# Transposing k and x1 by DMA, and projecting v one half of its features at a time

**Profiler page.** One profiled execution on the slowest core, in us unless ns is written; L12 is line 12 of the kernel. 1 busy time (PEld: TensorE's weight loads), 2 busy tenths in 40 slices (PEclk: granted clock), 3 DMA queues, 4 the chain that ended last, 5 costly groups with the idle time before them and its releaser, 6 DMA issues.

```text
span 1581.0 us, 23465 instructions; the slowest of 8 cores (1576.5 to 1581.0 us)
## 1 busy us (share of the span) xinstructions
PE 1549.6 (98%) x9154; PEld 726.8 (46%) x9154; DVE 429.1 (27%) x801; ACT 376.0 (24%) x581; POOL 175.8 (11%) x159
## 2 busy tenths in 40 slices
PE   5899999999999999999999999999999999999997
PEld 2344555545554554444444444444444444444443
DVE  1334434344444432122112112212112111212111
ACT  1132332323222243121112113112112112112111
POOL 2122222321211120010000000000000000000001
PEclk9999999999999999999999999999999999999999
DMA  9968776763311372511011011011012002002001
GB/s 141 174 136 161 145 143 131 151 124 94 105 55 54 101 247 94 180 67 40 1 67 41 1 60 47 1 41 67 1 40 68 0 21 87 1 8 74 0 1 54
DMA packets 38891, 119.49 MB, mean 76 GB/s; under 512 B 3840, under 2 KB 3840, under 8 KB 37760
## 3 DMA queue, kind: packets, MB, share of 16 engines
q1 hardware_dynamic: 28992, 81.81, 15.3%
q0 software_dynamic: 9792, 36.18, 14.7%
HBM read 120.59 MB, written 48.23 MB: 107 GB/s over the span
## 4 chain that ended last, share of the span: by engine, by line
PE 96%; DMA 3%; POOL 1%; ACT 0%; issue 0%; DVE 0%; POOLq 0%; DVEq 0%; ACTq 0%
PE ps L334 21%; PE ps L207 21%; PE ps L221 21%; PE ps L174 13%; PE ps L185 7%; PE ps L293 7%; DMA wv_bf<-wv 3%; PE ps L243 1%; PE ps L257 1%; PE ps L264 1%; PE ps L304 1%; PE ps L313 1%; PE ps L282 1%; POOL wqk_bf L595 0%; ACT sqs L525 0%
## 5 line engine op out<-in xcount | busy, mean ns | idle before, releaser
L221 PE MATMUL ps<-x_fm,wgu 128*128 128x512 bf16 x1536 | 362.9, 379 | 1.0 <-DVE h_fm L396 1.0
L207 PE MATMUL ps<-x_fm,wgu 128*128 128x512 bf16 x1536 | 362.9, 379 | 0.0
L334 PE MATMUL ps<-wd_bf,h_fm 128*128 128x512 bf16 x1536 | 332.8, 379 | 0.0
L396 DVE TENSOR_TENSOR h_fm<-silu_s,ps 128x512 bf16<-128x512 bf16 x192 | 132.1, 688 | 500.6 <-PE ps L221 467.0
L174 PE MATMUL ps<-x_fm,wqk_bf 128*128 128x512 bf16 x1024 | 242.8, 383 | 16.7 <-DMA wqk_bf<-wqk 16.6
L334 PEld LDWEIGHTS ps<-wd_bf,h_fm 128*128 128x128 bf16 x1536 | 150.3, 98 | 181.2
L207 PEld LDWEIGHTS ps<-x_fm,wgu 128*128 128x128 bf16 x1536 | 149.8, 98 | 180.2
L221 PEld LDWEIGHTS ps<-x_fm,wgu 128*128 128x128 bf16 x1536 | 149.6, 98 | 180.1 <-issue 1.4
L512 ACT ACTIVATE silu_s<-ps 128x512 bf16<-128x512 f32 x192 | 114.6, 597 | 480.2 <-PE ps L207 480.0
L525 ACT ACTIVATE sqs<-h1f 128x1024 bf16<-128x1024 f32 x64 | 67.5, 1054 | 375.0 <-DVE h1f L432 297.1
L174 PEld LDWEIGHTS ps<-x_fm,wqk_bf 128*128 128x128 bf16 x1024 | 94.0, 98 | 122.0 <-issue 20.6
(11 more groups left out here) (52 smaller groups left out, 557.7 us busy)
## 6 DMA issues: line engine op xcount, KB each, us to landing
xr<-x SPq DMA_DIRECT2D x32, 512.0 KB, 3.9
out<-h1f SPq DMA_DIRECT2D x32, 512.0 KB, 2.6
x_fm<-xT POOLq DMA_DIRECT2D x8, 1024.0 KB, 11.8
x1t_scr<-x_tm SPq DMA_DIRECT2D x32, 256.0 KB, 2.4
x1f_scr<-x1f SPq DMA_DIRECT2D x32, 256.0 KB, 3.2
wgu_scr<-wgu POOLq DMA_DIRECT2D x16, 512.0 KB, 8.6
x_fm<-x1f_scr SPq DMA_DIRECT2D x8, 1024.0 KB, 6.0
wgu<-wgu_scr SPq DMA_DIRECT2D x4, 2048.0 KB, 13.9
```

The lines of the kernel that those rows point to most:

```text
L207: ins = e.matmul(ps[:, b, :], pairs[hc // 4][:, 0, kc, (hc % 4) * P:(hc % 4 + 1) * P], x1_fm[:, f % 2, :, kc, :], start=(kc == 0), stop=(k ...
L221: ins = e.matmul(ps[:, b, :], pairs[hc // 4][:, 1, kc, (hc % 4) * P:(hc % 4 + 1) * P], x1_fm[:, f % 2, :, kc, :], start=(kc == 0), stop=(k ...
L334: ins = e.matmul(ps[:, b + n2, :], h_fm[:, hc, cc * P:(cc + 1) * P], wd[:, hc, n2 * 512:(n2 + 1) * 512], start=(hc == 0), stop=(hc == H3C ...
L396: e.tensor_tensor(h_fm[:, hc, :], silu_s[:, n % 2, :], ps[:, gu_bank(f, hc) + 1, :], ALU.mult).then_inc(sem["h"], 1)
```

**Starting point.**

| what | before |
|---|---|
| median of 3 runs | 1582.77 us (1582.39 to 1583.04) |
| the profiled execution, its own time | 1582.62 us |
| its span on the slowest core (core 5) | 1581.0 us |
| spans of the 8 cores | 1576.5 to 1581.0 us |
| TensorE (PE) busy | 1549.6 us, 98% |
| VectorE (DVE), ScalarE (ACT), GpSimd (POOL) busy | 429.1, 376.0, 175.8 us |
| chain that ended last | PE 96%, DMA 3%, POOL 1% |
| PE waits that the profile names | wqk load 16.6 us, wv loads 4.9 us, h_fm 1.0 us |
| DMA busy share, 0 to 60, 60 to 94, 94 to 700 us | 0.97, 0.76, 0.52 |
| store of x1f, 256 KB, from issue to landing | 3.2 us (median) |
| load of x1f, 1024 KB, from issue to landing | 6.0 us (median) |
| transposes of k (L304) and of x1 (L313) on PE | 256 and 256 instructions, 19.5 us busy each |
| first output-projection matmul (L293) starts | 79.95 us |

**Task.**

```
qkv = x @ Wqkv.T + b            # q, k, v per head; k scaled by 1/8
y   = ((q @ k.T) * causal) @ v  # per head
x1  = layernorm(x + y @ out_w.T + out_b)
h   = silu(x1 @ wg.T) * (x1 @ wu.T)     # hidden 3072, int weights / 127
out = layernorm(x1 + h @ wd.T)
```

**Patch.** Token-major k is made by a transposing DMA from SBUF to SBUF (`k_tokens` on the SyncE queue, one of 128x1024 per chunk), and feature-major x1 by a transposing DMA from the token-major copy in DRAM (`load_x1f`, one of 512x1024 per tile, same queue). The TensorE transposes, the two PSUM evacuations, the tile `x1f`, its scratch and its stores, and the identity matrix with its memset and select are gone. k lies in its own tile, chunk by chunk. The v projection runs over four token chunks of the first 512 features, then four of the second; before, the two halves alternated.

```diff
 # TensorE, projection
-                    s, n2 = (idx - 16) // 2, idx % 2
+                    n2, s = (idx - 16) // 4, idx % 4
+                    if T == 0 and s == 0:
+                        e.wait_ge(sem["wv%d" % n2], 16)
                     if idx < 18:
                         e.wait_ge(sem["qev" if b else "kev"], 8 * T + 8)
-                        if T == 0:
-                            e.wait_ge(sem["wv%d" % n2], 16)
 # TensorE, attend
-                e.wait_ge(sem["vev"], 8 * T + 2 * c + 2)
+                e.wait_ge(sem["vev"], 8 * T + c + 5)
 # TensorE, update_state
-                e.wait_ge(sem["ktev"], G + 1)
+                e.wait_ge(sem["kt%d" % (G % 2)], 16 * k_loads(G))
 # TensorE, loop over G
                 fill(G, 2)
-                if more:
-                    k_transposes(G + 1)
                 fill(G, 3)
                 out_projection(G)
                 fill(G, 4)
-                if G > 0:
-                    x1_transposes(G - 1)
                 fill(G, 5)
 # VectorE
-                if G > 0:
-                    x1_evacuation(G - 1)
 # ScalarE
-                if G + 1 < CHUNKS:
-                    k_tokens(G + 1)
 # SyncE
+            def k_tokens(G):
+                T, c = G // 4, G % 4
+                if c == 0:
+                    e.wait_ge(sem["kev"], 8 * T + 8)
+                if G > 1:
+                    e.wait_ge(sem["S"], s_evacs(G - 1))
+                e.dma_start_transpose(k_tm[:, G % 2, :].rearrange("p (a n) -> p a n", n=P),
+                                      k_fm[T % 2][:, c, :, :].rearrange("p a n -> p (a n)"),
+                                      ).then_inc(sem["kt%d" % (G % 2)], 16)
 
             def load_x1f(f):
-                e.wait_ge(sem["fm0"], 16 * (2 * f + 2))
-                e.wait_ge(sem["fm1"], 16 * (2 * f + 2))
+                e.wait_ge(sem["tm0"], 16 * (2 * f + 2))
+                e.wait_ge(sem["tm1"], 16 * (2 * f + 2))
...
-                e.dma_start(out=x1_fm[:, f % 2, :, :, :].rearrange("p s k t -> p s (k t)"),
-                            in_=x1f_scr[4 * f:4 * f + 4].rearrange("s p n -> p s n"),
-                            ).then_inc(sem["lf%d" % (f % 2)], 16)
+                e.dma_start_transpose(x1_fm[:, f % 2, :, :],
+                                      x1t_scr[f * 512:(f + 1) * 512, :]).then_inc(sem["lf%d" % (f % 2)], 16)
...
             e.dma_start(out=cols[:], in_=cols_h).then_inc(sem["cols"], 16)
+            k_tokens(0)
             e.wait_ge(sem["wv1"], 16)
             load_xr(0)
             load_xr(1)
             for G in range(CHUNKS):
+                if G + 1 < CHUNKS and (G + 1) % 16 < 15:
+                    k_tokens(G + 1)
                 if G == CHUNKS - 6:
                     load_x1f(0)
...
                 store_x1(G)
-                if G > 0:
-                    store_x1f(G - 1)
```

More of the change, by code:

```diff
@@ L26 @@
 EPS = 1e-5
-SC, YO, ST, TR = 2, 4, 6, 7
+SC, YO, ST = 2, 4, 6
 SEMAPHORES = (
-    "const", "cols", "vb", "ob", "wo0", "wo1", "xf0", "xf1", "xr0", "xr1", "tm0", "tm1", "fm0", "fm1",
+    "const", "cols", "vb", "ob", "wo0", "wo1", "xf0", "xf1", "xr0", "xr1", "kt0", "kt1", "tm0", "tm1",
     "wqk0", "wqk1", "wqk2", "wqk3", "wqk4", "wqk5", "wqk6", "wqk7", "wv0", "wv1",
@@ L38 @@
     "lf0", "lf1", "lt0", "lt1", "lt2", "lt3", "out0", "out1", "out2",
-    "proj", "kev", "qev", "vev", "kscale", "sc", "mask", "y", "yev", "S", "Sev", "kT", "ktev",
-    "op", "xob", "res", "sq", "mean", "var", "sqrt", "rstd", "ln", "x1T", "x1ev",
+    "proj", "kev", "qev", "vev", "kscale", "sc", "mask", "y", "yev", "S", "Sev",
+    "op", "xob", "res", "sq", "mean", "var", "sqrt", "rstd", "ln",
     "g", "u", "silu", "h", "dn",
@@ L51, in s_evacs, with k_loads @@
     return G - G // 16
+def k_loads(G):
+    return G // 2 + 1 - (G % 2) * ((G + 1) // 16)
 def gu_bank(f, hc):
@@ L85, in build_core_program @@
     wd_scr = nc.dram_tensor("wd_scr", [P, H3C * D], BF16, kind="Internal").ap()
-    x1t_scr = nc.dram_tensor("x1t_scr", [CHUNKS, P, D], BF16, kind="Internal").ap()
-    x1f_scr = nc.dram_tensor("x1f_scr", [CHUNKS, P, D], BF16, kind="Internal").ap()
+    x1t_scr = nc.dram_tensor("x1t_scr", [SEQS * L, D], BF16, kind="Internal").ap()
     probe = nc.alloc_sbuf_tensor("_base_probe", [P, 4], F32)
@@ L110, in build_core_program @@
     pairs.append(put("wgu5", [P, 2, DC, 512], BF16, base))
-    qk0, h_base = at("qk0", [P, 16, 512], BF16)
+    q0, h_base = at("q0", [P, DC, 512], BF16)
+    k0, _ = at("k0", [P, 4, DC, P], BF16)
     v0, _ = at("v0", [P, 4, D], BF16)
@@ L116, in build_core_program @@
     v1, wd_base = at("v1", [P, 4, D], BF16)
-    qk1, _ = at("qk1", [P, 16, 512], BF16)
+    q1, _ = at("q1", [P, DC, 512], BF16)
+    k1, _ = at("k1", [P, 4, DC, P], BF16)
     at_sb, _ = at("at_sb", [P, 2, HEADS, P], BF16)
@@ L120, in build_core_program @@
     y_fm, _ = at("y_fm", [P, DC, P], BF16)
-    x1f, _ = at("x1f", [P, 2, D], BF16)
     S_sb, _ = at("S_sb", [P, 512], BF16)
@@ L126, in build_core_program @@
     wd = put("wd_bf", [P, H3C, D], BF16, wd_base)
-    qk, v = (qk0, qk1), (v0, v1)
+    q_fm, k_fm, v = (q0, q1), (k0, k1), (v0, v1)
     x_fm, base = at("x_fm", [P, 2, DC, 512], BF16)
-    x1_fm = put("x1_fm", [P, 2, 4, DC, P], BF16, base)
+    x1_fm = put("x1_fm", [P, 2, DC, 512], BF16, base)
     h1f, _ = at("h1f", [P, 3, D], F32)
@@ L136, in build_core_program @@
     sqs, _ = at("sqs", [P, D], BF16)
-    ident, _ = at("ident", [P, P], BF16)
     mask, _ = at("mask", [P, P], BF16)
@@ L146, in build_core_program @@
     ps = nc.alloc_psum_tensor("ps", [P, 8, 512], F32)
-    tr = ps[:, TR, :].bitcast(BF16)
     mask8 = mask[:].unsqueeze(1).to_broadcast([P, 8, P])
@@ L207, in gate @@
                     ins = e.matmul(ps[:, b, :], pairs[hc // 4][:, 0, kc, (hc % 4) * P:(hc % 4 + 1) * P],
-                                   x1_fm[:, f % 2, :, kc, :], start=(kc == 0), stop=(kc == DC - 1))
+                                   x1_fm[:, f % 2, kc, :], start=(kc == 0), stop=(kc == DC - 1))
                 ins.then_inc(sem["g"], 1)
@@ L243, in scores @@
                     ins = e.matmul(ps[:, SC + h % 2, q * P:(q + 1) * P],
-                                   qk[T % 2][r0:r0 + 64, 8 + h // 2, c * P:(c + 1) * P],
-                                   qk[T % 2][r0:r0 + 64, h // 2, c * P:(c + 1) * P],
+                                   k_fm[T % 2][r0:r0 + 64, c, h // 2, :],
+                                   q_fm[T % 2][r0:r0 + 64, h // 2, c * P:(c + 1) * P],
                                    start=(q == 0), stop=(q == 3), skip_group_check=True)
@@ L265, in attend @@
                                        S_sb[r0:r0 + 64, pair * 64:(pair + 1) * 64],
-                                       qk[T % 2][r0:r0 + 64, pair, c * P:(c + 1) * P],
+                                       q_fm[T % 2][r0:r0 + 64, pair, c * P:(c + 1) * P],
                                        start=False, stop=True, skip_group_check=True)
@@ L325, in down @@
                 else:
-                    e.wait_ge(sem["x1ev"], CHUNKS)
                     e.wait_ge(sem["Sev"], s_evacs(CHUNKS - 1))
@@ L337, in down @@
                 ins.then_inc(sem["dn"], 1)
-            e.wait_ge(sem["const"], 7)
+            e.wait_ge(sem["const"], 5)
             for idx in range(24):
@@ L345, in _ @@
                     scores(0, 1)
-                if idx == 22:
-                    k_transposes(0)
             for G in range(CHUNKS):
@@ L369, in _ @@
                 up(0, hc)
-                if hc == 13:
-                    x1_transposes(CHUNKS - 1)
             for f in range(TILES):
@@ L382, in q_evacuation @@
                 e.wait_ge(sem["proj"], 24 * T + 2 * i + 2)
-                e.tensor_scalar(qk[T % 2][:, i, :], ps[:, 1, :], 1.0, cols[:, i:i + 1],
+                e.tensor_scalar(q_fm[T % 2][:, i, :], ps[:, 1, :], 1.0, cols[:, i:i + 1],
                                 ALU.mult, ALU.add).then_inc(sem["qev"], 1)
@@ L387, in v_evacuation @@
                 e.wait_ge(sem["proj"], 24 * T + 16 + j + 1)
-                s, n2 = j // 2, j % 2
-                e.tensor_tensor(v[T % 2][:, s, n2 * 512:(n2 + 1) * 512], ps[:, n2, :],
+                n2, s = j // 4, j % 4
+                e.tensor_tensor(v[T % 2][:, s, n2 * 512:(n2 + 1) * 512], ps[:, j % 2, :],
                                 vb_bc[:, n2 * 512:(n2 + 1) * 512], ALU.add).then_inc(sem["vev"], 1)
@@ L489, in _ @@
                     hidden(f, hc)
-                    if f == 0 and hc == 13:
-                        x1_evacuation(CHUNKS - 1)
                     if f > 0 and hc == 1:
@@ L503, in k_evacuation @@
                 e.wait_ge(sem["proj"], 24 * T + 2 * i + 1)
-                e.activation(qk[T % 2][:, 8 + i, :], ps[:, 0, :], AF.Identity, bias=cols[:, 8 + i:9 + i],
-                             scale=SCALE_K).then_inc(sem["kev"], 1)
+                if T > 1 and i == 0:
+                    e.wait_ge(sem["kt0"], 16 * k_loads(4 * T - 6))
```

(28 more changed lines are left out.)

**Outcome.** Change in run time: -0.86%.

| what | after |
|---|---|
| median of 6 runs | 1574.3 us (1562.22 to 1682.93); before, beside it, 1582.58 us |
| ratio to before | 0.9914, interval 0.9895 to 0.9934 |
| the profiled execution, its own time | 1562.22 us |
| its span on the slowest core (core 1) | 1560.4 us |
| spans of the 8 cores | 1556.6 to 1560.4 us |

What is left still scatters, from 1562 to 1574 us; before, it lay within 2 us.

A forecast was written before the change was run, and what follows sets the result against it. The prediction took TensorE to bound the kernel throughout: 1582.8 - 28.8 for transposes removed + about 2 for stray waits = 1556 us, with nothing counted for the start. Range: 1549 to 1572 us.

The forecast's parts named there:

- TensorE bounds the kernel, and a group costs 0.45 us: Whole kernel: TensorE is busy 98%; removing 64 groups of eight transposes, 0.45 us each, saves 28.8 us.
- Nothing gained at the start: Prologue: the 3.76 us wait for wv goes, but TensorE waits for wo instead; counted zero, within 3 us either way.
- plain transfers of that size land in 3.2 us, so I expect them in time: Each chunk: new 256 KB k transfers, issued about one chunk ahead, arrive before use, judged by plain transfers' 3.2 us.
- About 2 us of stray waits: Term of the sum, no place named: about 2 us added for stray waits.
- The rival named in advance: State updates: transposing DMAs take some 20 us, 30 updates wait about 3 us each, about 1650 us; slower had chance 0.16.

**Why the kernel gained half of what was predicted.**

The prediction was 1556 us; the ratio of the runs makes it 1569 us, faster by 13.6 us where 26.8 were forecast. It lies inside the range because the range reached to 1572 us, and not because a step of the prediction saw the loss.

**The main cause.** Eight transposes cost TensorE 0.45 us, and taking 32 such groups off it for x1 pays in full: with x1 alone by DMA (and v in the new order) the kernel took 1570.9 us, ratio 0.992, as much as the whole change. The other 32 groups, for k, pay nothing on balance: with k alone by DMA the kernel was slower than before, ratio 1.0054, because some k transfers land late, TensorE stands still for 8 to 13 us at a time, and goes on with slow matmuls (eight in 3.6 us instead of 1.9). With both, the ratio is 0.9914. In the middle of the work a late transfer strikes only some cores, but the time is that of the slowest.

**TensorE bounds the kernel, and a group costs 0.45 us: right.** A chunk fell from 17.19 to 16.30 us, which is two groups. With k of chunks 0 and 1 back on TensorE, a core that never waited for k fell from a span of 1578.5 us to 1552.3, by 26.2 us.

**Nothing gained at the start: right for the v order, wrong for the change.** The new v order alone gave 1584.7 us, ratio 1.0007: it takes away the wait for the second half of wv (3.76 us before), and TensorE waits 4.83 us for wo instead, as the prediction said. In the changed kernel something else came first: TensorE waited 10.8 us for the first k transfer, and the first output projection began 84.01 us into the span instead of 79.95. That is 4.1 us later, where at most 3 were allowed for.

**The step that failed: "plain transfers of that size land in 3.2 us, so I expect them in time".** The first k transfer landed 29.7 us after its issue, and with the first two chunks put back on TensorE a later one took 32.5 us on one core, which then waited 16.0 us. Two things were wrong with the 3.2 us. They were a median: the plain stores of x1f that they were read from took up to 10.1 us while the chunks ran, and 22.7 us behind the last weight loads (all stores of x1f, before):

```profile
DMA to landing us min/median/max: 2.3/3.2/22.7
```

And a plain transfer is no measure for a transposing one: that one moves as 1024 packets of 256 bytes, and at the start they took turns with the packets of the GpSimd queue, most of them of 4 KB, 498 to 501 in 10 us. Halving those packets brought the first landing to 20.4 us and the wait to 2.1 us or less on every core. When the other queue moved nothing, a k transfer landed in 3.4 us; the step named no stretch, and the prologue and the chunks with weight copies are not quiet.

**About 2 us of stray waits: too small.** In the profiled execution of the changed kernel, the shortest of all, it was 2.1 us for k and 1.7 us for h_fm, a tile that VectorE writes, in the chunks. The others are longer, up to 1574 us. With x1 alone by DMA executions lie within 1.3 us, with k alone they spread over 18 us. With the copies that convert the FFN weights issued one per chunk instead of two (and k of the first two chunks on TensorE) no k transfer took over 12.7 us, executions lay within 1.5 us, and the kernel took 1565.1 us; without that spreading they lay from 1564 to 1575 us. So the scatter comes with k transfers beside the weight copies. The long executions of the changed kernel itself were not traced.

**The rival named in advance** (each of 30 chunks waits 3 us, 1650 us) did not come: k transfers were late at the start and in a few chunks on some cores, with a median of 6.3 us on the slowest core.

**Open.** In a late transfer of the middle the small packets themselves took 0.23 us each for 4 us, the packets of the other queue were three times as slow as at the start, and 34 GB/s moved in all; turns alone do not explain that, and half-sized packets did not remove it (waits of 4.2 to 9.6 us on five of eight cores). Of the ten waits of over 4 us for k in the middle, in three kernels, nine ended between 178 and 192 us and one at 359 us. What slows the packets there, and on some cores only, was not found.

**What to carry to other kernels.**

Work taken off the bounding engine pays what the next group's start shows (0.45 us here), not the busy time (0.61), provided what replaces it is never late; a transfer that each step waits for has to be judged by its longest landing beside the heaviest traffic, not by its median (29.7 us against 6.3). A transposing DMA was many small packets here, 256 bytes each: give it to data that is needed much later (x1, a tile ahead), and keep on the engine what a step needs within one chunk, at least where bulk loads run. A wait of some 10 us costs more than its length: behind the 10.8 us the granted clock was 0.52 for 4 us, and eight matmuls took 3.29 us instead of 1.90.

**What the runs showed of the hardware that was not expected.**

Transposing DMAs made 63,488 packets of 256 bytes (30 x 1024 for k, 8 x 4096 for x1) out of 94,756; before there were 38,891 packets in all.

A transposing DMA also holds the queue that issues it: in the changed kernel at least 1.30 us for 128x1024, but 19.18 us when the DMA engines were busy, and 4.43 to 23.13 us for 512x1024, where plain issues take about 0.34 us. The SyncE queue at the start:

```profile
46.11 1.56 SPq L618 DMA_TRANSPOSE k_tm<-k  x1
54.09 0.95 SPq L606 DMA_DIRECT2D xr<-x  x2
55.09 19.18 SPq L618 DMA_TRANSPOSE k_tm<-k  x1
89.12 0.33 SPq L606 DMA_DIRECT2D xr<-x  x1
```

Everything behind it in the queue waits too, which is how the k transfer of chunk 30 came late when the weight copies were spread over more chunks.

The Trainium skill, "Advanced Engine Details and Errata", section "X-Bar Transpose (TRN2)", says that transposing DMAs are as fast as regular ones on this chip. In quiet stretches this case comes near it (256 KB in 3.1 us at the least, against 2.3 us at the least for the plain stores of x1f before). Beside the busy queue of the start it took 29.7 us; no plain transfer of that size on this queue ran there to compare.
